# Transposes that nobody reads, placed in TensorE's pauses at the start and near the end

**Profile.** One profiled execution on the slowest core, in us unless ns is written; L12 is line 12 of the kernel. 1 busy time (PEld: TensorE's weight loads), 2 busy tenths in 40 slices (PEclk: granted clock), 3 DMA queues, 4 the chain that ended last, 5 costly groups with the idle time before them and its releaser, 6 DMA issues. The chain is left out here.

```text
span 1893.3 us, 40617 instructions
## 1 busy us (share of the span) xinstructions
PE 1822.8 (96%) x16315; PEld 1595.4 (84%) x16315; DVE 1401.7 (74%) x4047; ACT 1014.5 (54%) x1833; POOL 375.9 (20%) x326
## 2 busy tenths in 40 slices
PE   5689999999999999999999999999999999999988
PEld 4579888888988889888888988889888888988877
DVE  7877687776877777787776877777787776877741
ACT  4354556546464554556546464554556556465533
POOL 2002111121212212111121212212111221212213
PEclk8799999999999999999999999999999999999989
DMA  5000000000000000000000000000000000000000
GB/s 192 1 16 1 7 17 2 22 1 15 8 2 22 2 22 1 7 17 2 22 1 18 6 1 22 2 22 1 7 16 2 22 1 19 5 2 7 1 7 6
DMA packets 33322, 25.97 MB, mean 14 GB/s; under 512 B 10416, under 2 KB 30192, under 8 KB 32880
## 3 DMA queue, kind: packets, MB, share of 16 engines
q1 hardware_dynamic: 33136, 23.38, 4.0%
HBM read 19.18 MB, written 4.19 MB: 12 GB/s over the span
## 5 line engine op out<-in xcount | busy, mean ns | idle before, releaser
L1108 PEld LDWEIGHTS ybank<-w2s,ht 128*128 128x128 f32 x4096 | 500.1, 191 | 26.8 <-issue 7.7
L1108 PE MATMUL ybank<-w2s,ht 128*128 128x128 f32 x4096 | 519.1, 276 | 0.0
L558 ACT ACTIVATE ht<-hbank,b1s 128x512 f32<-128x512 f32 x512 | 348.4, 687 | 312.3 <-PE hbank L899 306.6
L453 POOL TENSOR_TENSOR setup_area<-setup_area,gates 128x512 f32<-128x512 f32 x128 | 134.3, 1049 | 1192.0 <-DVE setup_area L883 1192.0
L897 PE MATMUL hbank<-x_hi,w_hi 128*128 128x512 f32 x512 | 228.9, 447 | 1.3
L468 ACT ACTIVATE p1t<-bank 64x512 f32<-64x512 f32 x256 | 151.6, 592 | 106.0 <-PE bank L1059 104.6
L898 PE MATMUL hbank<-x_lo,w_hi 128*128 128x512 f32 x512 | 202.7, 396 | 0.0
L899 PE MATMUL hbank<-x_hi,w_lo 128*128 128x512 f32 x512 | 201.8, 394 | 0.0
L780 DVE TENSOR_TENSOR s<-bank,mask_s 128x512 f32<-128x512 f32 x128 | 88.2, 689 | 126.0 <-PE bank L1050 77.4
L457 POOL TENSOR_TENSOR setup_area<-setup_area 128x512 f32<-128x512 f32 x128 | 171.1, 1336 | 10.0
L468 ACT ACTIVATE qt<-bank 128x512 f32<-128x512 f32 (+1 forms) x192 | 105.7, 559 | 96.7 <-PE bank L1001 61.0
(11 more groups left out here) (189 smaller groups left out, 3256.3 us busy)
## 6 DMA issues: line engine op xcount, KB each, us to landing
x_in<-in_x SPq DMA_DIRECT2D x16, 256.0 KB, 2.9
ct<-in_ctx_t SPq DMA_DIRECT2D x16, 256.0 KB, 3.2
out<-setup_area SPq DMA_DIRECT2D x16, 256.0 KB, 2.3
mask_s<-in_mask SPq DMA_DIRECT2D x32, 64.0 KB, 2.9
w2s<-in_w SPq DMA_DIRECT2D x1, 2048.0 KB, 10.8
setup_area<-in_w SPq DMA_DIRECT2D x1, 2048.0 KB, 9.1
mask_u<-in_mask SPq DMA_DIRECT2D x16, 64.0 KB, 3.2
v<-in_wkv_t SPq DMA_DIRECT2D x1, 512.0 KB, 4.2
```

The source lines that it names most:

```text
L453: pool.tensor_tensor(y, y, wide(gates[:, :, e], D), ALU.mult).then_inc(y_weighed.semaphore, 1)
L558: act.activation(ht[:, n % HT_SLOTS, :], hbank[:, n % 2, :], ACT.Relu, bias=b1s[:, n:n + 1])\
L1108: mm = pe.matmul(ybank[:, e % 2, tok(t)], ht[:, n % HT_SLOTS, tok(t)], w2s[:, n, :], start=(f == 0 and t == 0), stop=(f == FC - 1 and t == ...
```

**Timings so far.**

| what | value |
|---|---|
| time, median of 3 runs | 1897.03 us (1894.96 to 1897.38) |
| profiled execution, its own time | 1895.33 us |
| span of the profiled execution | 1893.3 us |
| TensorE busy (PE) | 1822.8 us, 96% |
| VectorE busy (DVE) | 1401.7 us, 74% |
| ScalarE busy (ACT) | 1014.5 us, 54% |
| granted TensorE clock, mean | 0.989 of full |
| PE waiting for `xn` of DVE before `turn` (L933), first 240 us | 12.0 us, 3 times |
| PE idle before the second `turn` | 5.97 us |
| PE idle before the two pairs of `hqt` (L1001) | 4.80 and 2.95 us |

**Computes.**

```python
x = x + _L0_xattn_ref(_layernorm(x), ctx_1024, ctx_1024, mask0, Wq, Wk, Wv)
x = x + _L0_ffn_ref(_layernorm(x), w_gate, w_up, w_down)   # fp4 quantize-dequantize, silu(gate) * up, down
x = x + _L1_xattn_ref(_layernorm(x), ctx_1024, mask1, Wq, Wkv, Wout, b_out)   # 16 heads of 64
xt = _layernorm(x)
gates = entmax_bisect(xt @ Wr + br)
h = relu(einsum('td,edf->etf', xt, W1) + b1)
y = einsum('etf,efd->etd', h, W2) + b2
x = x + einsum('etd,te->td', y, gates)
return x
```

**Patch.** Transposes of the identity into `ybank` are issued at fixed points of TensorE's program: 28 at the start, 172 in six places of the first iteration, 36 before `turn3` and 10 before `logits` of the last group. Nobody reads their results. Those before `turn3` first wait until the previous group's last expert has been taken out of `ybank`.

```diff
+START_TURNS, TURN3_TURNS, LOGIT_TURNS = 28, 36, 10
...
-    s += setup("consts") + w2(1) + w1(1) + a("turn", 1) + w2(2) + y() + w1(2) + w2(1) + a("gate_up", 0)
+    s += setup("consts") + w2(1) + w1(1) + setup("idle", 40) + a("turn", 1) + w2(2) + y() + w1(2) + w2(1) + setup("idle", 10) + a("gate_up", 0)
...
-    s += a("hqt", 0) + w2(1) + a("hqt", 1) + w2(1) + w1(2) + w2(1) + y() + a("down", 0) + w2(1) + a("down", 1)
-    s += a("hqt", 2) + a("hqt", 3) + w1(1) + a("down", 2) + a("down", 3) + w1(1) + w2(2) + setup("w1_split")
-    s += a("norm", 2) + w1(2) + w2(2) + a("turn", 2) + setup("w1_low") + y() + w1(1) + w2(1) + a("q1", 0)
+    s += setup("idle", 48) + a("hqt", 0) + w2(1) + a("hqt", 1) + w2(1) + w1(2) + w2(1) + y() + a("down", 0) + w2(1) + a("down", 1)
+    s += setup("idle", 30) + a("hqt", 2) + a("hqt", 3) + w1(1) + a("down", 2) + a("down", 3) + w1(1) + w2(2) + setup("w1_split")
+    s += a("norm", 2) + w1(2) + w2(2) + setup("idle", 38) + a("turn", 2) + setup("w1_low") + y() + w1(1) + w2(1) + setup("idle", 6) + a("q1", 0)
...
             pe.wait_ge(ident_set.semaphore, 1)
             pe.wait_ge(const_set.semaphore, 1)
+            for _ in range(START_TURNS):
+                pe.transpose(ybank[:, 0, 0:P], ident[:, :], ident[:, :])
+
+            def stay_busy(n, at):
+
+                for _ in range(n):
+                    pe.transpose(ybank[:, at, 0:P], ident[:, :], ident[:, :])
+
+            def idle(g, n):
+                stay_busy(n, 1)
...
             def turn3(g):
+                if is_last(g):
+                    pe.wait_ge(y_kept.semaphore, y_kept.at(g - 1, EXPERTS - 1))
+                    stay_busy(TURN3_TURNS, 0)
                 pe.wait_ge(normed3.semaphore, normed3.at(g, 1))
...
             def logits(g):
+                if is_last(g):
+                    stay_busy(LOGIT_TURNS, 0)
                 pe.wait_ge(x4_done.semaphore, x4_done.at(g, 1))
```

More of the change, by code:

```diff
@@ L1112, in w2_ @@
                     mm.then_inc(y_filled.semaphore, 1)
-            run({"ffn_weights": ffn_weights, "consts": consts_wait, "turn": turn, "q0": q0, "v0": v0_, "s0": s0, "pt0": pt0, "pv0": pv0, "gate_up": gate_up,
+            run({"ffn_weights": ffn_weights, "consts": consts_wait, "idle": idle, "turn": turn, "q0": q0, "v0": v0_, "s0": s0, "pt0": pt0, "pv0": pv0, "gate_up": gate_up,
                  "hqt": hqt_, "down": down, "v1": v1_, "q1": q1, "k1": k1, "s1": s1_, "pt1": pt1, "o1": o1,
```

**After the run.** New time over old: 0.9971, so close to no change.

| what | before | after |
|---|---|---|
| time, median of 7 runs | 1896.82 us (1894.96 to 1897.73) | 1890.65 us (1889.74 to 1892.76) |
| ratio, with 95% interval | | 0.9971 (0.9961 to 0.9981) |
| profiled execution, its own time and span | 1895.33, 1893.3 us | 1892.76, 1890.9 us |
| granted clock, mean of the profiled execution | 0.989 | 0.995 |

By the ratio the change makes the kernel faster by 0.29%, which is 5.5 us of 1896.82; the two medians lie 6.2 us apart. The transposes that nobody reads are called fillers here. The two profiled executions differ by only 2.4 us of span. The one after is the slowest of its seven, the one before is among the faster of its kind, and the reason is the subject of what follows.

A forecast was written before the change was run, and what follows sets the result against it. TensorE was taken to bound the steady state, but to wait for VectorE where the change acts. First iteration 4.6 us, start zero and last group 3 us sum to 7.6 us, giving 1889.5 us, range 1886.0 to 1893.5.

The forecast's parts named there:

- The fillers hold the clock: In TensorE's pauses: fillers keep the granted clock up, which shortens matmuls standing between two waits; no size of its own.
- The term of the first iteration, 4.6 us: First iteration: later turns 0.45 us each, gate_up 1.3, second hqt and down 1.7, first q1 0.7; together 4.6 us.
- The turn's own 0.45 us: First iteration: each of the two later turns gives 0.45 us at full clock.
- The step that failed: that this gain then stays: After the first iteration: its 4.6 us were counted in full in the 7.6 us total for the kernel.
- The last group, 3 us: Last group: turn3 gives 0.45 us, logits 0.8 us, first expert matmuls about 1.8 us; together 3 us.
- The start, zero: Kernel start: 28 cold fillers delay the first turn by about 1 us and pay that back in q0; zero.
- The strongest way to slower, 1909 us: Filled pauses: clock falls anyway, half-pace fillers overshoot by 2 to 5 us each, ending near 1909 us; slower 0.07.

**Why the prediction was right in its direction and a little large in its size.**

**The fillers hold the clock: right, though not every time.** The forecast was that transposes in TensorE's pauses keep the granted clock from falling, so that the work between two waits of TensorE goes at full clock. With 36 transposes in the pause before the last group's third layer norm, the clock stayed at 1.00 where it had fallen to 0.50, the four turns behind it took 0.66 us instead of 1.11 us, and none of the fillers ran over into the work behind it there. In two of the four traces with the last group's fillers the clock fell a little later, at the first expert's matmuls, and in one it fell near 69 us, behind the six fillers before the first query projection. The Trainium skill, page "TensorE: Matmul & The Clock Gate", section "Part 4: PE-mode transpose", says that a transpose "doesn't count as PE-busy the same way". No trace here agrees for these float32 transposes against an identity, and the measurement decides: 36 of them in 4.09 us, with nothing else on TensorE, held the clock.

**The term of the first iteration, 4.6 us: 4.0 us up to the first transposed softmax of the second attention.** The steps, by how far the lead grew in the two traces: 1.25 us by the first transposed hidden tile (forecast 0.45 for the turn and 1.3 for gate_up), nothing during the quantization on VectorE (as forecast), 1.3 us by the next turn (forecast 1.7), 0.5 us by the first query projection (0.45), and 1.0 us by the first transposed softmax (0.7). The turn's own 0.45 us bought nothing: VectorE had an unrelated step of 1.78 us ahead of the split that gate_up waits for, and gate_up started at 39.37 us against 39.31.

**The step that failed: that this gain then stays.** The sum took the 4.6 us over to the end without looking at the pauses that the change leaves unfilled. In the profiled execution the clock fell again near 77 and near 105 us, each fall took about 2 us, and the whole lead of 4.0 us was gone at the second group's first turn, 112.87 us in both kernels. With 46 more transposes in those pauses the clock stayed at 1.00, the turn came at 108.81 us, and the kernel took 1888.77 us: 8.2 us less than before by the ratio, where the change gives 5.5, and 1.9 us less than the change by the medians.

The traced execution of the kernel before kept its clock in those pauses, but it doesn't always. The kernel with the last group's fillers alone has the same program up to there, and in its trace the clock fell near 82 and near 109 us and the turn came at 114.77 us. Against that trace the change was still 1.9 us ahead at the turn, and two kernels with the same 172 fillers in the first iteration (one without those of the last group, one without those at the start) 2.7 and 3.7 us, although the clock fell between 75 and 79 us and again between 105 and 107 us in all three. So these pauses cost both kernels, and on average part of the gain is left: with the fillers of the start and the first iteration alone the kernel took 1894.05 us, a gain of 2.8 us where 4.6 was forecast.

**How near the time came is in part luck.** The forecast of 1889.5 us left out two losses that partly cancel: that of the change in the pauses left open, and that of the kernel before in the same pauses. The forecast's steps were read from an execution of 1895.33 us, while 27 executions of that kernel have a median of 1897.62.

**The last group, 3 us: 2.5 us where the clock holds, 2.1 us on average.** The turn gave 0.44 us and the logits 0.8 us, as forecast; the first expert matmuls gave 1.3 us and not 1.8, because ScalarE's activations of 0.69 us a chunk now hold up the third chunk (it starts 0.47 us after the last matmul of the second began, where the others follow in 0.23). With the last group's fillers alone the kernel took 1894.91 us, 2.1 us less than before; in its profiled execution the clock fell once more behind them, and only 1.3 us were left there. The same happened in the trace of the kernel without the fillers at the start (21.24 us from the projection out to the second matrix, before 22.53).

**The start, zero: no run tells it from zero.** The forecast was that the 28 fillers at the start delay the first turn by about 1 us and win that back. The kernel without the 28 transposes at the start took 1892.68 us, ratio 0.9973 against 0.9971 with them; both intervals reach 1.5 to 2 us to either side, so an effect of 1 us is not excluded. Without them the first turn came at 9.46 us. In one traced execution they delayed it to 11.17 us and everything up to 66 us was 0.9 us behind the other one, in which it came at 10.21 us and nothing was late by 21 us.

**The strongest way to slower, 1909 us: did not happen.** In the pauses of the first iteration and the last group the fillers ran at full pace, 40 in 4.53 us and 48 in 5.40 us, and left 0.8 to 1.6 us of each wait. That is 0.113 us for one; the forecast counted about 0.12, which four transposes in 0.63 us don't give by themselves.

So the main cause of the measured 5.5 us is the granted clock in the first iteration and in the last group: 2.8 us and 2.1 us alone, 4.9 us added up, against 5.5 us together, within the intervals. What no run settles is how often each of the later falls comes; there are three traces with the first iteration's 172 fillers and no more, and they show both falls, and two traces without these fillers, of which one shows them.

**What to carry to other kernels.**

Fillers on an engine whose clock falls in pauses are worth the work that stands between two waits of that engine, not the time spent at half clock: here about 42 us at half clock in the profiled execution before (1893.3 us times the missing 0.011, doubled; the slow start, where the granted clock is shown as 1.00, is not in it) cost 6.5 us of span against the execution that had full clock throughout (1893.3 against 1886.8). Follow the lead along the trace past the place where the change ends, because pauses left without fillers can take it back. Where a clock varies between executions, a single pair of traces can show half of a gain (2.4 of 5.5 us here), so size it by medians and by what a kernel with the clock held gives.

**What the runs showed of the hardware.**

The same program gets a different clock from one execution to the next. Over 27 executions of the kernel before, the mean granted clock lay between 0.984 and 0.989; the four at 0.989 took 1894.71 to 1895.48 us and the two at 0.984 took 1899.79 and 1899.93 us. The kernel of the change without the fillers at the start shows the same: 1890.23 to 1891.54 us in the four executions at 0.997, 1894.22 to 1894.92 us in the four at 0.994.

The slow start also ends at different places of the same work: 28 identical transposes from 5.6 us on took 4.73 us in one execution and 5.69 us in another. The profile's granted clock doesn't show this: it is 1.00 up to 32 us in all six traces, while four transposes at 9.46 us took 1.09 us and four at 21.13 us took 0.60. The Trainium skill, page "TensorE: Matmul & The Clock Gate", section "What's actually happening", says that the number of slow matmuls at the start is "run-variable"; these traces agree.

Pauses of 1.4 to 1.5 us before the last group's turn and before its logits, with the turn and ten fillers between them, were followed by a fall of the clock in two of the four traces that have them (to 0.53 over two microseconds in one, to 0.50 in the other), while the two others kept 1.00.
